# Selective scan on one core: the carried state enters through a column ahead of the input term

**Profiler page.** How to read it: one execution, slowest core, us unless ns; L and a number is a source line. 1 busy time by engine, 2 the same in 40 slices (tenths; PEclk the granted TensorE clock), 3 DMA queues, 4 the chain that set the end, 5 groups by cost and what they waited for, 6 DMA issues and landing times. The chain is left out here.

```text
span 20803.5 us, 231739 instructions
## 1 busy us (share of the span) xinstructions
PE 15443.3 (74%) x59692; PEld 5884.0 (28%) x59692; DVE 17848.7 (86%) x14538; ACT 11289.1 (54%) x14133; POOL 15972.3 (77%) x5612
## 2 busy tenths in 40 slices
PE   5566676777677777767677667676776599989999
PEld 3311111111111111111111111111111255556666
DVE  4399999999999999999999999999999322248888
ACT  6655555555555555565555555555556212125555
POOL 3399999999999999999999999999999433314444
PEclk8766666666666666666666666666666799999999
DMA  3377777777777777777777777777777233323233
GB/s 162 145 176 173 177 175 173 176 172 177 176 173 177 173 176 175 173 178 175 174 176 172 177 176 173 177 173 177 175 174 177 94 111 110 111 83 114 109 115 110
DMA packets 1421929, 3295.53 MB, mean 158 GB/s; under 512 B 293105, under 2 KB 516100, under 8 KB 1377284
## 3 DMA queue, kind: packets, MB, share of 16 engines
q1 hardware_dynamic: 1420548, 3279.76, 60.4%
HBM read 2555.89 MB, written 700.71 MB: 157 GB/s over the span
## 5 line engine op out<-in xcount | busy, mean ns | idle before, releaser
L658 POOL TENSOR_TENSOR dbu<-du,bb 128x1536 f32<-128x1536 f32 x3072 | 10540.6, 3445 | 1186.1 <-DVE h L757 1166.1
L568 ACT ACTIVATE psum_da<-delta,a_neg 128x768 f32<-128x768 f32 x6144 | 5523.4, 903 | 5474.8 <-DVE h L757 5412.2
L757 DVE TENSOR_TENSOR_SCAN h<-psum_da,h,dbu 128x768 f32<-128x768 f32 x4096 | 7230.2, 1801 | 56.3 <-ACT psum_da L568 56.2
L764 DVE TENSOR_TENSOR h<-h,psum_c 128x1536 f32<-128x1536 f32 x2304 | 3980.5, 1728 | 1.0 <-PE psum_c L408 1.0
L425 PE MATMUL psum_y<-h,fold 128*32 128x384 f32 x24576 | 3685.8, 711 | 1.3 <-DVE h L764 1.1
L757 DVE TENSOR_TENSOR_SCAN h<-psum_da,dbu 128x768 f32<-128x768 f32 x2048 | 3492.8, 1741 | 81.5 <-ACT psum_da L568 55.5
L408 PE MATMUL psum_c<-parts,pick 96*128 96x384 bf16 x2304 | 995.7, 432 | 3389.2 <-DVE h L764 3388.8
L666 POOL TENSOR_TENSOR h<-h,cb 128x1536 f32<-128x1536 f32 x768 | 2439.1, 3176 | 0.0
L1226 PE MATMUL proj_psum<-proj_y,proj_w 128*128 128x384 f32 x6144 | 1991.2, 487 | 17.2 <-ACT proj_y L1303 17.2
L408 PEld LDWEIGHTS psum_c<-parts,pick 96*128 96x128 bf16 x2304 | 233.6, 101 | 5710.9 <-DVE h L764 5617.0
L1270 DVE SCALAR_TENSOR_TENSOR proj_xin<-proj_psum,proj_bias,proj_xin 128x768 f32<-128x768 f32 x192 | 195.4, 1018 | 1550.1 <-PE proj_psum L1226 1526.3
(11 more groups left out here) (239 smaller groups left out, 20539.5 us busy)
## 6 DMA issues: line engine op xcount, KB each, us to landing
delta<-delta_spill SPq DMA_DIRECT2D x1536, 384.0 KB, 6.9
du<-delta_spill SPq DMA_DIRECT2D x1536, 384.0 KB, 12.4
bb<-bc_spill SPq DMA_DIRECT2D x6144, 96.0 KB, 2.5
delta_spill<-delta SPq DMA_DIRECT2D x384, 384.0 KB, 2.7
delta_spill<-du SPq DMA_DIRECT2D x384, 384.0 KB, 2.6
cb<-bc_spill SPq DMA_DIRECT2D x1536, 96.0 KB, 2.4
xs<-normed_input SPq DMA_DIRECT2D x640, 192.0 KB, 3.2
norm_x<-in_x SPq DMA_DIRECT2D x64, 1152.0 KB, 12.9
```

The lines of the kernel that those rows point to most:

```text
L568: act.activation(psum_da[k % DA_RING][:, 0:LC], delta4[k // DS % 2][:, b, :], ACT.Exp, scale=a_neg[:, g * DB + b:g * DB + b + 1]).then_inc ...
L658: pool.tensor_tensor(dbu[k // 2 % DBU_RING][:], du4[k // DS % 2][:, b:b + 2, :], spread(bb[g][:], 2, LC), ALU.mult).then_inc(s_dbu, 1)
L757: dve.tensor_tensor_scan(hk[:, 1:LC + 1], psum_da[k % DA_RING][:, 0:LC], dbu[k // 2 % DBU_RING][:, k % 2, :], hk[:, LC:LC + 1] if c else 0 ...
L764: dve.tensor_tensor(h[:, g * DB:(g + 1) * DB, t:t + HB], h[:, g * DB:(g + 1) * DB, t + 1:t + 1 + HB], spread(psum_c[:, 0:HB], DB, HB), ALU ...
```

**Timings so far.**

| | before |
|---|---|
| time, median of 3 runs | 20801.43 us (20800.39 to 20803.58) |
| the profiled execution's own time | 20805.28 us |
| its span | 20803.5 us |
| scan stage, 1100 to 16,200 us: VectorE busy | 14872.74 of 15100 us |
| the same stretch: GpSimd busy | 13934.69 us |
| the same stretch: TensorE (matmul) busy | 10565.60 us |
| the same stretch: ScalarE busy | 8972.74 us |

**Reference program.**

```python
def step(h, inp):
    d_t, B_t, C_t, u_t = inp
    dA = jnp.exp(d_t[:, :, None] * A)
    h = dA * h + d_t[:, :, None] * B_t[:, None, :] * u_t[:, :, None]
    y = jnp.einsum('bds,bs->bd', h, C_t)
    return (h, y)
_, ys = jax.lax.scan(step, h0, (delta.swapaxes(0, 1), Bm.swapaxes(0, 1), Cm.swapaxes(0, 1), xconv.swapaxes(0, 1)))
```

**Modification.** ScalarE, before the decay of every even scan of the second and third chunk, copies column LC of two states of h into a new column 0 of the `dbu` tile of that pair. The input term and the decay move to columns 1 to 768; column 0 of both PSUM tiles is set to 0.0 once. The scans of these two chunks run over 769 columns with initial value 0.0, so their first step gives 0 * 0 + carry, and write column 0 of h as well. The first chunk's scans still cover 768 columns, from column 1. VectorE waits for a new semaphore before each pair.

```diff
+CARRIES = (STEPS - DS) // 2
...
-        dbu = [sb(f"dbu{j}", [P, 2, LC]) for j in range(DBU_RING)]
+        dbu = [sb(f"dbu{j}", [P, 2, LC + 1]) for j in range(DBU_RING)]
...
+                if c and b % 2 == 0:
+                    act.activation(dbu[k // 2 % DBU_RING][:, :, 0:1], h[:, g * DB + b:g * DB + b + 2, LC:LC + 1], ACT.Identity
+                                   ).then_inc(s_carry, 1)
                 act.wait_ge(s_scan, i * BODY + (k + 1 - DA_RING + CREDIT))
-                act.activation(psum_da[k % DA_RING][:, 0:LC], delta4[k // DS % 2][:, b, :], ACT.Exp,
+                act.activation(psum_da[k % DA_RING][:, 1:LC + 1], delta4[k // DS % 2][:, b, :], ACT.Exp,
                                scale=a_neg[:, g * DB + b:g * DB + b + 1]).then_inc(s_da, 1)
...
-                pool.tensor_tensor(dbu[k // 2 % DBU_RING][:], du4[k // DS % 2][:, b:b + 2, :], spread(bb[g][:], 2, LC), ALU.mult
+                pool.tensor_tensor(dbu[k // 2 % DBU_RING][:, :, 1:LC + 1], du4[k // DS % 2][:, b:b + 2, :], spread(bb[g][:], 2, LC), ALU.mult
                                    ).then_inc(s_dbu, 1)
...
+            for r in range(DA_RING):
+                dve.memset(psum_da[r][:, 0:1], 0.0)
...
-                dve.tensor_tensor_scan(hk[:, 1:LC + 1], psum_da[k % DA_RING][:, 0:LC], dbu[k // 2 % DBU_RING][:, k % 2, :],
-                                       hk[:, LC:LC + 1] if c else 0.0, ALU.mult, ALU.add).then_inc(s_scan, 1)
+                if c and b % 2 == 0:
+                    dve.wait_ge(s_carry, i * (SEQS * CARRIES) + (k // STEPS * CARRIES + (k % STEPS - DS) // 2 + 1 + CREDIT))
+                t = 0 if c else 1
+                dve.tensor_tensor_scan(hk[:, t:LC + 1], psum_da[k % DA_RING][:, t:LC + 1], dbu[k // 2 % DBU_RING][:, k % 2, t:LC + 1],
+                                       0.0, ALU.mult, ALU.add).then_inc(s_scan, 1)
```

More of the change, by code:

```diff
@@ L149, in mamba @@
         s_c, s_y = sem("c_broadcast"), sem("y_added")
-        s_da, s_dbu, s_scan = sem("da_ready"), sem("dbu_pairs_ready"), sem("scan_done")
+        s_da, s_dbu, s_scan, s_carry = sem("da_ready"), sem("dbu_pairs_ready"), sem("scan_done"), sem("carry_copied")
         s_mul, s_pmul = sem("hc_by_vector"), sem("hc_by_pool")
@@ L502, in _ @@
         def _(act):
-            for s in (s_bcv, s_mid, s_da, s_u, s_z, s_abs, s_exp, s_ln, s_silu_u, s_silu_z, s_oe):
+            for s in (s_bcv, s_mid, s_da, s_carry, s_u, s_z, s_abs, s_exp, s_ln, s_silu_u, s_silu_z, s_oe):
                 act.sem_inc(s, CREDIT)
```

**Estimate beforehand.** The prediction took VectorE to set the pace in the scan stage. Its sum was 20801 - 217 (cheaper initial values) + 70 (deeper stalls) = 20654 us, given as 20,655 us, between 20,580 and 20,770.

**After the run.** The edit saved 0.78% of the run time.

| | before | after |
|---|---|---|
| time, median of 4 runs | 20800.91 us (20792.65 to 20803.58) | 20634.3 us (20630.78 to 20646.13) |
| the profiled execution's own time | 20805.28 us | 20635.09 us |
| its span | 20803.5 us | 20633.3 us |
| scan stage: first scan's start to last gate's end | 15176.0 us | 15010.0 us |

The changed kernel takes 0.9922 of the time before, 95% interval 0.991 to 0.9934: 166.6 us less by the medians. The stage, read from VectorE's timeline (1054.87 to 16230.82 us before, 1053.10 to 16063.05 us after), is 166.0 us shorter, so the gain lies in the scan stage.

A forecast was written before the change was run, and what follows sets the result against it.

The forecast's parts named there:

- The first term of the sum: Scan stage, VectorE: 4096 scans no longer read a column of h as initial value, 0.053 us each, 217 us less.
- The second: Scan stage: VectorE's stalls on ScalarE deepen by some 0.55 us per sequence over 128 sequences, 70 us more.
- its two parts: Per stall with carried scans: 0.2 us for a ScalarE copy and about 0.1 us because VectorE arrives earlier.
- Scans with a column as initial value step every 1.715 us: Scan stage, VectorE: start to start 1.715 us with a column, 1.66 us with constant 0; 0.055 us difference per scan.
- The term for the 769th column: Carried scans on VectorE: the extra column costs 1.66/768 = 0.002 us per scan.
- The kernel is paced by VectorE: Scan stage, about 1,050 to 16,230 us: shortening VectorE's work there shortens the kernel nearly one for one.
- GpSimd had room: Scan stage: GpSimd gets a slightly tighter schedule but still has room; no time was charged for it.
- The stalls deepen by 70 us: After table loads around a Silu and at softplus pieces between decays: about three places per sequence, those with carried scans charged.
- Most copies fall into idle time: ScalarE: 2048 copies, estimated at 0.21 us each, 430 us in all, mostly run while it waits for VectorE.
- The strongest way to the other side: Copies delay every pair's decays, two-tile ring leaving little slack: 2048 x 0.21 us exposed, about 21,010 us; slower overall chance 0.07.
- VectorE's wait on the carry adds nothing: Before carried scans: VectorE's extra wait is met long before the decay it waits for anyway, so no time added.

**Why the prediction was right, and where its terms were off.**

The prediction was 20,655 us, 146 us below the kernel before; measured were 20634.3 against 20800.91 us, 166.6 us less. The direction, the main mechanism and the time held. The first term of the sum was too small by 23 us. The second came within 4 us, but by luck: its two parts were wrong by 21 and 25 us, in opposite directions.

The main cause of the gain is the initial value of the scans. With the constant 0 in place of the column of h in the scans of the second and third chunk (so without the carry), and nothing else changed, VectorE was busy 248.0 us less over the scan stage, and the kernel took 20599.1 us against 20797.9 us. With a zeroed column in place of the constant in the 2048 scans of the first chunk it took 20929.3 us, and those scans went from 1741 to 1799 ns. So a one-column operand as initial value costs 0.06 us per scan, in either of the two tiles that were tried, both in SBUF.

- *"Scans with a column as initial value step every 1.715 us, those with the constant every 1.66 us; with the extra column that is 0.053 us x 4096 = 217 us."* The size was off: VectorE's busy time in the stage fell by 239.7 us, 0.0585 us for each of the 4096 scans, the added column included. Two pairs read off a timeline in hundredths of a us carry an error of some 0.005 us, which 4096 multiplies to 20 us. The groups' means, 1801 against 1741 ns, were at hand and give 0.060 us. The term for the 769th column was right: VectorE was busy 8.4 us more over 4096 such scans than with the constant and 768 columns.
- *"The kernel is paced by VectorE, so its gain counts nearly one for one."* Right, with the deeper stalls counted apart as the sum did: of 239.7 us less work, 73.7 us came back as idle time, and the stage became 166.0 us shorter. GpSimd had room as forecast: VectorE waited for its input terms only before the first scan, 25.0 us against 25.3 us.
- *"The stalls deepen by 70 us: in those of about three places per sequence that have carried scans, 0.2 us for a copy and 0.1 us because VectorE arrives earlier."* The total was 73.7 us, but the forecast's split, two parts for the copies to one for the early arrival, or 47 and 23 us, was nearly the reverse of what was measured. The copies cost 26 us, whether added to the old kernel (VectorE idle 229.7 to 256.3 us) or left out of the new one (303.4 to 277.7 us). An earlier VectorE costs 48 to 51 us: 51.4 us with the constant alone, 48.0 us in the changed kernel without its copies. The two effects add: 25.7 + 48.0 = 73.7 us. The early arrival was charged at too few places. A sequence has four: with the constant alone the stop after the Silu of u grows by 0.12 us, the stop after the Silu of z, where the first chunk's scans follow and there is no copy, by 0.12 us, and two stops for softplus by 0.06 and 0.07 us. The listed waits overstate the growth at 86.6 us, because they leave out 120 stops of 0.11 us in the kernel before.
- *"Most copies fall into idle time."* Right: 26 of 397 us show. The copies that count stand behind the table load after the Silu of u: VectorE's idle time before carried scans is 22.3 us longer with the copies than without (93.0 against 70.7 us), at one stop per sequence, about 0.17 us each. The other 4 us lie in scattered stops before scans that have no copy, and that the copies cause them is not shown. The next section of ScalarE's timeline of the changed kernel (start, length, operation) shows one that counts and, after softplus, one that does not:

```profile
1094.73 1.28 ACT L556 ACT_TABLE_LOAD   x1
1096.02 0.21 ACT L569 ACTIVATE dbu<-h 128x2 f32<-128x2 f32 x1
1096.13 1.71 ACT L572 ACTIVATE psum_da<-delta,a_neg 128x768 f32<-128x768 f32 x2
```

```profile
1102.65 0.52 ACT L551 ACTIVATE soft<-soft 128x384 f32<-128x384 f32 x1
1103.08 0.19 ACT L569 ACTIVATE dbu<-h 128x2 f32<-128x2 f32 x1
1103.27 0.91 ACT L572 ACTIVATE psum_da<-delta,a_neg 128x768 f32<-128x768 f32 x1
```

VectorE's timeline of the same stretch of the changed kernel:

```profile
1097.31 3.41 DVE L766 TENSOR_TENSOR_SCAN h<-psum_da,dbu 128x769 f32<-128x769 f32 x2 [0.76 <-ACT psum_da L572]
1100.64 0.93 DVE L781 TENSOR_TENSOR z<-z,psum_y 128x768 f32<-128x768 f32 x1
1101.48 1.75 DVE L766 TENSOR_TENSOR_SCAN h<-psum_da,dbu 128x769 f32<-128x769 f32 x1
1103.40 0.56 DVE L752 SCALAR_TENSOR_TENSOR delta<-psum_w,soft 128x384 f32<-128x384 f32 x1 [0.17 <-ACT soft L551]
1103.88 3.40 DVE L766 TENSOR_TENSOR_SCAN h<-psum_da,dbu 128x769 f32<-128x769 f32 x2
1108.11 0.56 DVE L752 SCALAR_TENSOR_TENSOR delta<-psum_w,soft 128x384 f32<-128x384 f32 x1 [0.84 <-ACT soft L551]
```

After the Silu VectorE stands still 0.76 us. At the same place the kernel before shows 0.47 us and the kernel with the constant alone 0.59 us, so 0.12 us is the earlier VectorE and 0.17 us the copy. After softplus VectorE waits for the softplus piece, which stands ahead of the copy in ScalarE's program and takes 0.52 us with or without it, so the copy does not delay it. The wait of 0.17 us is the same in the kernel with the constant alone. It is not new: in the kernel before VectorE ends its scan at 1105.08 us and starts on delta at 1105.20 us, a stop of 0.12 us that its timeline shows without a note:

```profile
1103.27 1.81 DVE L757 TENSOR_TENSOR_SCAN h<-psum_da,h,dbu 128x768 f32<-128x768 f32 x1
1105.20 0.56 DVE L746 SCALAR_TENSOR_TENSOR delta<-psum_w,soft 128x384 f32<-128x384 f32 x1
```

One faster scan, 0.06 us, brings it to 0.17 us, over the 0.15 us from which waits are listed; that is why the listed waits for softplus went from 127 to 247 in number in every kernel with fast scans, and stayed at 127 with the copies alone. The step that went wrong was to charge the copy and the early arrival together, at the places with carried scans: a copy costs only where it stands ahead of what VectorE waits for, at one place per sequence, and an early arrival costs at every place where VectorE waits.

The table loads of that stretch last 1.28 us each. By the Trainium skill, "ScalarE: Activation LUTs", section "What ACT_TABLE_LOAD costs", a load takes about 1283 ns whatever the set. The trace agrees.

- *The strongest way to the other side was that every copy is exposed, for about 21,010 us.* It fell: the copies added to the kernel before made it 25 us slower (20822.9 against 20797.9 us), not 400.
- *"VectorE's wait on the carry adds nothing."* It was never tested by itself; the 26 us of the copies include it. The rows above agree with it: the copy ends at 1096.23 us, and the scan starts at 1097.31 us, released by its decay.

The trace of the kernel before shows scans with the constant at 1741 ns and scans with a column at 1801 ns, under the same operation. The Trainium skill, "VectorE: DVE Perf Modes", section "Scalar operands", says that a scalar operand is either a constant held in the instruction or a one-column operand read per partition. How the engine spends the extra 60 ns no run here shows.

**What to carry to other kernels.**

Where an engine runs back to back, look at each small operand of its most frequent instruction: 0.06 us of 1.8 us, 4096 times, was 1.2% of the kernel, of which 0.8% was left as gain, and the operand could be replaced by an element of a stream that was read anyway. Work moved to a slacker engine cost time here only where it stood between that engine's backlog and what the busy one waited for, so place it behind that; this placement is argued from one stop that paid and one that did not, and was not tried by itself. And charge the speed-up itself: a faster engine arrives earlier at every point where it waits for another, and that took back 48 to 51 of some 240 us, nearly twice the 26 us of the moved work. When two runs are compared by their waits, compare the whole idle time as well: a list with a lower limit shows a stop that grows past the limit as a new one.

**What the runs showed of the hardware that was not expected.**

- The cost of a one-column initial value was the same for both tiles that were tried: 1799 ns from h, which the scans write, and 1799 ns from a tile that is only read; 1738 to 1741 ns with the constant.
- An activation of 128x2 with strided input and output took 194 ns (2048 of them, 396.8 us), close to the 208 ns of a 128x8 one in the kernel before.
- A scan of 769 columns was as long in the mean as one of 768 (both 1740 ns in the changed kernel); only the sum over 4096 shows the added column: 8.4 us, 0.002 us each. That is close to the mean over the columns: 1740/768 = 2.27 ns per column, twice that of a multiplication, 1726/1536 = 1.12 ns. By the Trainium skill, "DVE: opcode table, instruction layouts, handler registers and perf-mode slots", section "Datapath and trigger behaviour", the scan runs at half throughput. The trace agrees.
